# The delta rule stage: fixed places for projection, walk and routing among the steps of a pair

**Trace summary.** The page is one execution under the profiler, slowest core; times in us unless marked ns, Lnnn a source line. Parts: engine busy times, 40 slices in busy tenths (PEclk is TensorE's granted clock), DMA queues, the critical chain, the costliest instruction groups (busy, mean ns, idle before and its releaser), DMA issues. The chain is left out here.

```text
span 4327.9 us, 62549 instructions
## 1 busy us (share of the span) xinstructions
PE 3362.0 (78%) x23189; PEld 2350.7 (54%) x23196; DVE 2226.4 (51%) x4914; ACT 1719.7 (40%) x4163; POOL 731.4 (17%) x724
## 2 busy tenths in 40 slices
PE   3588888888887788887377777326659999999998
PEld 3356655656665566656266655215534554555554
DVE  5456666566667556665134533704433444544444
ACT  1455655665566566664022211002113433323331
POOL 0000001510002500012402310142310110101110
PEclk6799977898988889986588988658768999999999
DMA  4200000400001400001388834257640000000000
GB/s 134 90 16 16 21 6 26 161 21 14 13 11 31 156 16 21 16 7 45 131 248 266 270 127 140 67 175 245 227 151 16 20 25 25 11 20 21 20 16 15
DMA packets 230106, 330.71 MB, mean 76 GB/s; under 512 B 34352, under 2 KB 154800, under 8 KB 229424
## 3 DMA queue, kind: packets, MB, share of 16 engines
q1 hardware_dynamic: 188080, 234.29, 16.9%
q0 software_dynamic: 22528, 67.26, 4.3%
q10 hardware_dynamic: 19200, 25.17, 1.6%
HBM read 224.68 MB, written 101.97 MB: 75 GB/s over the span
## 5 line engine op out<-in xcount | busy, mean ns | idle before, releaser
L523 PE MATMUL banks<-s_d_xT,s_w_qkvg 128*128 128x512 f32 x640 | 356.8, 686 | 24.6 <-DMA s_d_xT<-xnT 17.9
L2320 ACT ACTIVATE s_g_pT<-banks 128x1536 f32<-128x1536 f32 (+1 forms) x96 | 153.0, 1594 | 451.6 <-PE banks L2208 451.6
L616 DVE SCALAR_TENSOR_TENSOR s_d_kq<-banks,s_conv_w,s_d_kq 128x511 f32<-128x511 f32 (+2 forms) x384 | 286.3, 747 | 45.3 <-ACT s_d_kq L568 34.9
L2284 DVE TENSOR_REDUCE s_g_nmax<-banks 128x4 f32<-128x512 f32 (+3 forms) x128 | 188.0, 1490 | 192.4 <-PE banks L2192 192.4
L839 ACT ACTIVATE s_d_X<-s_d_Xc 32x256 f32<-32x256 f32 x320 | 131.9, 412 | 267.9 <-DVE s_d_Xc L870 192.9
L2633 PE MATMUL banks<-s_m_we,s_m_tT 128*128 128x512 f32 x512 | 233.9, 602 | 3.4 <-DVE s_m_x L2696 3.2
L1561 PE MATMUL banks<-s_q_xsT,s_q_w 128*128 x1008 | 169.0, 294 | 65.7 <-DMA s_q_w<-w12p 47.2
L1561 PEld LDWEIGHTS banks<-s_q_xsT,s_q_w 128*128 128x128 f32 x1008 | 160.8, 206 | 95.8 <-issue 81.9
L1471 PE MATMUL banks<-c_ident,s_q_xs 128*128 128x128 f32 x256 | 49.1, 341 | 208.1 <-DMA s_q_xs<-xs 199.4
L523 PEld LDWEIGHTS banks<-s_d_xT,s_w_qkvg 128*128 128x128 f32 x640 | 125.5, 215 | 142.3 <-issue 126.6
L809 ACT ACTIVATE s_d_TB<-banks 32x256 f32<-32x256 f32 x512 | 190.6, 372 | 16.3 <-PE banks L747 11.7
(11 more groups left out here) (367 smaller groups left out, 7871.2 us busy)
## 6 DMA issues: line engine op xcount, KB each, us to landing
s_q_w<-w12p SPq DMA_DIRECT2D x252, 257.0 KB, 4.3
s_q_xs<-xs SPq DMA_DIRECT2D x32, 516.0 KB, 5.2
s_q_acc<-xs SPq DMA_DIRECT2D x32, 512.0 KB, 4.4
s_r_xT<-xfT SPq DMA_DIRECT2D x12, 1024.0 KB, 6.2
s_r_work<-xf SPq DMA_DIRECT2D x24, 512.0 KB, 3.9
og<-s_d_o SPq DMA_DIRECT2D x16, 512.0 KB, 3.1
s_b_og<-og SPq DMA_DIRECT2D x8, 1024.0 KB, 9.2
s_x_in<-x SPq DMA_DIRECT2D x8, 512.0 KB, 4.6
```

The source lines that it names most:

```text
L523: ins = e.matmul(bk[6 + j % 2][:], w[:, par, c, self.COL[what] + h * P:self.COL[what] + (h + 1) * P], xT[:, c, :], start=(c == 0), stop=(c ...
L616: e.scalar_tensor_tensor(d[:, a:], bk[6 + j % 2][:, 0:SEQ - a], cw[:, par, k0 + 3 - a:k0 + 4 - a], d[:, a:], ALU.mult, ALU.add).then_inc(s ...
L2284: e.tensor_reduce(self.nmax[:, t, :].rearrange("p (k d) -> p k d", k=4)[:, :, 16], psum[:, 0:4, a:a + (t + 1) * P], AX.X, ALU.max, negate= ...
L2320: e.activation(self.pT[c][:], psum[:, 0:4, 0:self.COLUMNS[c]], ACT.Exp).then_inc(self.exped, 1)
```

**Starting point.**

| what | before |
|---|---|
| device time, median of 3 (range) | 4325.72 us (4314.11 to 4337.37) |
| profiled execution: its own time | 4329.82 us |
| profiled execution: span | 4327.9 us |
| granted TensorE clock, mean | 0.85 |
| busy share PE, DVE, ACT, POOL | 78%, 51%, 40%, 17% |
| first and last start of the projections' matmuls (L523) | 150.2 and 1898.6 us |

**Task.**

```python
q = _l2norm(_causal_dw_conv_silu(x @ Wq, conv_q))   # 4 taps, then SiLU; k the same
v = _causal_dw_conv_silu(x @ Wv, conv_v)            # not normalised
def step(state, inp):                               # for each token, per head
    q_t, k_t, v_t, a_t, b_t = inp
    retained = jnp.einsum('bhvk,bhk->bhv', state, k_t)
    rk = retained[..., None] * k_t[:, :, None, :]
    vk = v_t[..., None] * k_t[:, :, None, :]
    state = a4 * (state - b4 * rk) + b4 * vk
    return (state, jnp.einsum('bhvk,bhk->bhv', state, q_t))
out = out * rms * o_norm_w * jax.nn.silu(x @ Wg)
```

**Modification.** The three generators get fixed places. `PROJECTION`, `WALKS` and `ROUTES` say after which step of a pair how many of their steps come: none after steps 0, 1, 2 and 4, one of each after step 3. The projection's ten items (matmul, tap 0, taps 1 to 3) are three steps apart and not two, and a call's projection has 52 steps. A pair's state walk comes wholly in the pair after it.

The sums of squares are made in another way. Before, k and q were both turned by TensorE, ScalarE squared each 128x128 block with an accumulated sum, and VectorE made the decayed keys. After, k alone is turned; ScalarE squares a tile's four heads in one instruction and makes the decayed keys by four scaled copies; VectorE reduces the squares. For q, GpSimd squares a head's 128x512 and TensorE multiplies the squares, as weights, by one column of ones.

```diff
@@ -431,7 +431,13 @@
     ITEMS = [("v", 0), ("v", 1)] + [(n, h) for h in range(H) for n in "kq"]
-    STEPS, ITEM, GATE, VALUE, TURN = 50, 2, 22, 26, 30
+    STEPS, ITEM, GATE, VALUE, TURN = 52, 2, 30, 34, 38
+    PROJECTION = {3: 1, 5: 2} | {k: 3 for k in range(7, 30, 4)} | {k: 1 for k in range(9, 30, 4)}
+    WALKS = ({3: 1, 5: 1} | {k: 1 for k in (6, 9, 10, 13, 14, 17, 18, 21, 22, 25)}, {3: 1, 5: 1, 29: 3} | {k: 1 for k in (6, 9, 10, 13, 14, 17, 18, 21, 22, 25, 26, 27, 28)})
+    ROUTES = {3: 1, 5: 1, 29: 2} | {k: 1 for k in (6, 9, 10, 13, 14, 17, 18, 21, 22, 25, 26)}
     def __init__(self, g, routes):
@@ -449,7 +455,8 @@
         self.vT = sb("d_vT", [P, 2, SEQ])
-        self.square, self.sums = sb("d_square", [P, 2, H, P]), sb("d_sums", [P, 2, TPB * H])
+        self.square, self.sums = sb("d_square", [P, 2, H, P]), sb("d_sums", [P, TPB * H])
         self.norm, self.inv2, self.eq = sb("d_norm", [P, TPB * H]), sb("d_inv2", [P, TPB * H]), two("eq", [P, TPB * H])
@@ -475,6 +482,7 @@
         self.tap0, self.silu, self.gate_made, self.v_made, self.norm_root = (sem(n) for n in ("tap0", "silu", "gate_made", "v_made", "norm_root"))
         self.tap, self.scaled, self.kdec_made = (sem(n) for n in ("tap", "scaled", "kdec_made"))
         self.k_squared, self.q_squared, self.v_scaled, self.gate_weighted = (sem(n) for n in ("k_squared", "q_squared", "v_scaled", "gate_weighted"))
+        self.k_summed, self.q_summed = (sem(n) for n in ("k_summed", "q_summed"))
         self.G, self.E_made, self.KQ, self.M_made, self.D_made = (sem(n) for n in ("G", "E_made", "KQ", "M_made", "D_made"))
@@ -501,16 +509,16 @@
                 e.dma_start(self.kd[par][:].rearrange("p k t h -> p k (t h)"), D["kinds"][par, :, :, ds(b * TPB, TPB)].rearrange("p k t h -> p k (t h)")).then_inc(self.kd_in[par], 16)
             yield
-    def at(self, u, first, count):
-        j = (u - first) // 2
-        return j if (u - first) % 2 == 0 and 0 <= j < count else None
+    def at(self, u, first, count, apart=2):
+        j = (u - first) // apart
+        return j if (u - first) % apart == 0 and 0 <= j < count else None
     def project_tensor(self, e, n):
         g, bk, par = self.g, self.g.bank, n % 2
         xT, w, vT, kq = self.xT, self.w, self.vT, self.kq[n % 3]
         for u in range(self.STEPS):
-            j, q, r, t = self.at(u, self.ITEM, 10), self.at(u, self.GATE, 2), self.at(u, self.VALUE, 2), self.at(u, self.TURN, 2 * TPB)
+            j, q, r, t = self.at(u, self.ITEM, 10, 3), self.at(u, self.GATE, 2), self.at(u, self.VALUE, 2), self.at(u, self.TURN, TPB)
             if j is not None:
                 what, h = self.ITEMS[j]
                 if j == 0:
@@ -518,7 +526,7 @@
                 if j >= 2:
                     e.wait_ge(self.tap, 3 * (10 * n + j - 1))
                 elif n:
-                    e.wait_ge((self.q_squared, self.kdec_made)[j], 4 * n)
+                    e.wait_ge((self.scaled, self.kdec_made)[j], 4 * n)
                 for c in range(KC):
                     ins = e.matmul(bk[6 + j % 2][:], w[:, par, c, self.COL[what] + h * P:self.COL[what] + (h + 1) * P], xT[:, c, :], start=(c == 0), stop=(c == 1))
                 ins.then_inc(self.projected, 1)
@@ -542,21 +550,28 @@
                         ins = e.transpose(bk[7 - r][:, (t2 % 2) * 256 + h * P:(t2 % 2) * 256 + (h + 1) * P], vT[:, h, t2 * P:(t2 + 1) * P], g.ident[:])
                 ins.then_inc(self.v_turned, 1)
             if t is not None:
-                t, k = t // 2, t % 2
                 e.wait_ge(self.silu, 10 * n + 10)
                 if t == 0:
-                    e.wait_ge(self.v_made, 2 * n + 1 + k)
+                    e.wait_ge(self.v_made, 2 * n + 1)
                 else:
-                    e.wait_ge((self.kdec_made, self.q_squared)[k], 4 * n + t)
+                    e.wait_ge(self.kdec_made, 4 * n + t)
                 for h in range(H):
-                    ins = e.transpose(bk[7 - k][:, h * P:(h + 1) * P], kq[:, h, k, t * P:(t + 1) * P], g.ident[:])
-                ins.then_inc((self.k_turned, self.q_turned)[k], 1)
+                    ins = e.transpose(bk[7][:, h * P:(h + 1) * P], kq[:, h, 0, t * P:(t + 1) * P], g.ident[:])
+                ins.then_inc(self.k_turned, 1)
+            h = self.at(u, self.TURN + 2, H)
+            if h is not None:
+                if h == 0:
+                    e.wait_ge(self.v_made, 2 * n + 2)
+                e.wait_ge(self.q_squared, 4 * n + h + 1)
+                for t in range(TPB):
+                    ins = e.matmul(bk[6][:, t * H + h:t * H + h + 1], self.square[:, 1].rearrange("p h n -> p (h n)")[:, t * P:(t + 1) * P], g.ones[:, 0:1], start=True, stop=True)
+                ins.then_inc(self.q_summed, 1)
             yield
     def project_scalar(self, e, n):
         g, bk, par, cw = self.g, self.g.bank, n % 2, self.cw
         for u in range(self.STEPS):
-            j, i, q, r, t = self.at(u, self.ITEM + 1, 10), self.at(u, self.ITEM + 5, 9), self.at(u, self.GATE + 1, 2), self.at(u, self.VALUE + 1, 2), self.at(u, self.TURN + 1, 2 * TPB)
+            j, i, q, r, t = self.at(u, self.ITEM + 1, 10, 3), self.at(u, self.ITEM + 6, 9, 3), self.at(u, self.GATE + 1, 2), self.at(u, self.VALUE + 1, 2), self.at(u, self.TURN + 1, TPB)
             if j is not None:
                 what, h = self.ITEMS[j]
                 k0 = self.TAP[what] + 4 * h
@@ -582,29 +597,27 @@
                 e.wait_ge(self.v_turned, 2 * n + r + 1)
                 e.activation(self.v[par][:, 2 * r:2 * r + 2], bk[7 - r][:].rearrange("p (t h n) -> p t h n", t=2, h=H), ACT.Copy).then_inc(self.v_made, 1)
             if t is not None:
-                t, k = t // 2, t % 2
-                if n and t == 0:
-                    e.wait_ge(self.scaled, 4 * n)
-                    e.wait_ge(self.norm_root, n)
-                turned, squared = ((self.k_turned, self.k_squared), (self.q_turned, self.q_squared))[k]
-                e.wait_ge(turned, 4 * n + t + 1)
+                e.wait_ge(self.k_turned, 4 * n + t + 1)
                 if 4 * n + t:
-                    e.wait_ge(squared, 4 * n + t)
+                    e.wait_ge(self.k_summed, 4 * n + t)
+                e.activation(self.square[:, 0], bk[7][:].rearrange("p (h n) -> p h n", h=H), ACT.Square).then_inc(self.k_squared, 1)
+                if t == 0:
+                    e.wait_ge(self.kd_in[par], 16 * (n // 2 + 1))
                 for h in range(H):
-                    ins = e.activation(self.square[:, k, h, :], bk[7 - k][:, h * P:(h + 1) * P], ACT.Square, accum_out=self.sums[:, k, H * t + h:H * t + h + 1])
-                ins.then_inc(squared, 1)
-            if u == self.TURN + 18:
+                    ins = e.activation(self.kdec[par][:, t, h, :], bk[7][:, h * P:(h + 1) * P], ACT.Copy, scale=self.kd[par][:, 5, t, h:h + 1])
+                ins.then_inc(self.kdec_made, 1)
+            if u == self.TURN + 11:
                 if n:
                     e.wait_ge(self.v_scaled, n)
                 e.wait_ge(self.scaled, 4 * n + 1)
-                e.activation(self.norm[:], self.sums[:, 0], ACT.Sqrt).then_inc(self.norm_root, 1)
+                e.activation(self.norm[:], self.sums[:], ACT.Sqrt).then_inc(self.norm_root, 1)
             yield
     def project_vector(self, e, n):
         g, bk, par, cw = self.g, self.g.bank, n % 2, self.cw
         me, weights = self.scaled, self.kd[par][:, 2:4].rearrange("p k t h -> p k (t h)")
         for u in range(self.STEPS):
-            j, t = self.at(u, self.ITEM + 2, 10), self.at(u, self.TURN + 2, 2 * TPB)
+            j, t = self.at(u, self.ITEM + 2, 10, 3), self.at(u, self.TURN + 2, TPB)
             if j is not None:
                 what, h = self.ITEMS[j]
                 k0, d = self.TAP[what] + 4 * h, self.dest(n, what, h)
@@ -614,18 +627,19 @@
                     else:
                         e.wait_ge(self.tap, 3 * (10 * n + j) + a - 1)
                     e.scalar_tensor_tensor(d[:, a:], bk[6 + j % 2][:, 0:SEQ - a], cw[:, par, k0 + 3 - a:k0 + 4 - a], d[:, a:], ALU.mult, ALU.add).then_inc(self.tap, 1)
-            if t is not None and t % 2 == 0:
-                t //= 2
-                if t == 0:
-                    e.wait_ge(self.kd_in[par], 16 * (n // 2 + 1))
+            if t is not None:
+                if n and t == 0:
+                    e.wait_ge(self.norm_root, n)
                 e.wait_ge(self.k_squared, 4 * n + t + 1)
-                e.tensor_tensor(self.kdec[par][:, t], bk[7][:].rearrange("p (h n) -> p h n", h=H), self.kd[par][:, 5, t, :, None].broadcast_to((P, H, P)), ALU.mult).then_inc(self.kdec_made, 1)
-            if u == self.TURN + 17:
-                e.wait_ge(self.q_squared, 4 * n + 4)
+                e.tensor_reduce(self.sums[:, H * t:H * t + H], self.square[:, 0], AX.X, ALU.add).then_inc(self.k_summed, 1)
+            if u == self.TURN + 10:
+                e.wait_ge(self.kd_in[par], 16 * (n // 2 + 1))
+                e.wait_ge(self.k_summed, 4 * n + 4)
```

(31 more changed lines are left out.)

**Predicted.** TensorE was taken as fullest, busy 1407 of 1700 us, its idle time set by the pairs' chain. Per call 4 + 2.5 us off, 1.5 + 1 on, over 16 calls some 70 us off: 4255 us, range 4165 to 4360.

**Effect.** Run time went up by 3.4%.

The changed kernel takes 4464.24 us (median of 10 runs, 4455.12 to 4488.39), the kernel before 4324.74 us in the same comparison: a ratio of 1.034, 95% interval 1.0314 to 1.0366, so 139.5 us or 3.4% slower.

The account below looks back on a forecast made before the run.

Parts of the forecast that it names:

- TensorE gains some 1.5 us of work a call: On TensorE, dropping sixteen turns of q (2.4 us) and adding sixteen products by ones (about 4) adds some 1.5 us.
- The clean setup: In the setup, two Exp table loads a call and no gate product between two Exps: 4 us a call off.
- ScalarE's relief: On ScalarE, about 8 us a call given back; copies no longer queue behind squares, 2 to 3 us off.
- The second turn of k that waits for ScalarE: Two turns of k after one step; the second waits for ScalarE's square and copies, about 1 us a call added.
- The empty gaps ahead of a level's transpose: TensorE's wait for VectorE before the next level's transpose, 79 us idle in the stretch, may grow with little filling left.
- The way to the other side: Gaps before transposes double and late GpSimd stops TensorE: 3 us a call longer, 4375 us; chance of slower 0.22.

**Why the prediction was wrong.**

The forecast was 4255 us, a gain of some 70; measured was a loss of 139.5 us, outside its range. The main cause is TensorE's clock, which the sum did not have at all. The new way to form the queries' sums of squares takes sixteen 128-column turns of q from TensorE and puts sixteen one-column products there. Leaving just those turns out of the kernel before, with nothing put in their place, took it from 4322 to 4445.7 us, with the granted clock from 0.88 to 0.79 over the stage and no more idle time on TensorE. Taking the one-column products out gave back 77 us where the new squares stood in the old order of steps, and 64 us in the changed kernel.

An estimate of what the clock cost the changed kernel, from the traces of calls 2 to 15: TensorE's busy time at half clock rose from 27.1 to 45.0 us a call. A turn of four blocks took 0.60 us at full clock and 1.09 at half, so about 0.45 of such time is lost, 8 of the 12.1 us by which a call grew. TensorE's idle time grew by 1.8 us, and the rest is added work. The clock is not all of it: with the queries' squares as four 512-column products the stage had the clock of the kernel before, 0.88, and the kernel still took 4392.2 us, as a call had 3.1 us more idle time than before and more work.

Step by step:

- "TensorE gains some 1.5 us of work a call": this is the step that failed. It priced the turns of q at 2.4 us, as a gain, and the products at 4, by durations at full clock, and took TensorE's time for the sum of its instructions. Taking the turns away cost 124 / 16 = 7.7 us a call, and the products 64 / 16 = 4.0 to 77 / 16 = 4.8 us. So the price of the products was near, and the gain from the turns was a loss. The engine changes between two levels of clock, 1.2 and 2.4 GHz, and what it granted in the second half of a call depended on what TensorE was given there. The products are not what lowers it each time: of the 15 second pairs of the changed kernel that have them, the clock fell 0.3 to 2.5 us behind the first product in seven, and 1.2 to 27.9 us before it in eight.
- The clean setup, put at 4 us a call off: right for the setup itself, and mostly taken back elsewhere. The setups of a call's two pairs got 4.6 us shorter, 29.8 to 25.2 us, and Exp's loads fell to two a call as forecast. But both gate products, one from the second pair's setup and one from the end of the first pair, now stand between the first and the second product of level 1 in the second pair, and that stretch took 11.8 us in place of 5.2. The prediction put nothing for the place they went to. As the first pair is rid of one of them (2.89 us in the kernel before), an estimate from these lengths leaves some 1 us a call of the 4. How much of level 1's growth is clock is not separated.
- The fixed places as such were a gain. With them put into the kernel before, with its own squares, it took 4207.7 us, 120 us less. Of that the tail of the stage is some 50 us, which the prediction did not see. The rest, 4 to 5 us a call, is the size forecast for the setup but did not come from it: the setups took 31.7 us there, and first pairs behind their setup 6.1 us less, with 7.8 us less at half clock. The first gate product had left the first pair there too, which is some 3 of the 6.1.
- ScalarE's relief, put at 2 to 3 us a call: its busy time fell from 70.7 to 66.3 us a call, but no run shows a gain by it. The kernel before with the new squares and no products took 4463.0 us, and the kernel before with its own squares and no turns of q 4445.7 us. TensorE has the same instructions in both, and ScalarE less to do in the first. The 17 us between them are not resolved (ratios 1.0294 to 1.039 and 1.0249 to 1.0305), and the first also has its turns of k closer together.
- The second turn of k that waits for ScalarE, put at 1 us a call: right in kind, too small. Moving the turns four steps apart gave 37 us (2.3 a call) with the products in place and 46 us (2.9 a call) without.
- The empty gaps ahead of a level's transpose: they grew little, from 5.5 to 6.4 us a call. The way to the other side that the prediction named, those gaps doubled and a late GpSimd, was not what happened; TensorE's wait for GpSimd's squares ahead of the products was 9.3 us in 1700.

Two readings were off without deciding anything: a call of the kernel before took 118.3 us, not 112, and the terms of the sum make 4.0 us a call, 64 in all.

The account for the changed kernel, from 4325 us: places -120; turns of q gone, +124 at the old places; the new chain +17 there; products +64; the two turns of k together +37 to +46. That is +122 to +131 of 139.5 measured. It is not closed by that. That the turns of q weigh as much at the new places as at the old is taken over, not run: the changed kernel with turns apart and no products was 146 us slower than the fixed places alone, and 124 + 17 = 141 would fill that. But the two kernels differ in more, and the gate products in level 1 could be some 33 us of it, by the lengths of setups and level 1. How the 146 us are shared stays open.

Of the Trainium skill, "TensorE: Matmul & The Clock Gate", section "What's actually happening", says that the gate follows how busy TensorE has been recently. A clock that falls when work is taken off fits that, but the busy time of the profile does not tell it: in the second half of second pairs of the kernel without turns of q TensorE was busy for 85 to 99% of each tenth, and the clock was low for 70 to 93% of it. The same page, section "Part 4: PE-mode transpose", says that a transpose does not count as busy for the gate in the way a matmul does. Here the measurement speaks against it: with sixteen transposes of 128 columns fewer a call, the clock in the stage fell from 0.88 to 0.79.

**What to carry to other kernels.**

Where the granted clock moves between its two levels within a stage, price a change of TensorE's work by a run, not by the durations in the rows: work taken off, or wide work replaced by one-column products, can slow all that stands near it. Four products of 512 columns in place of sixteen of one column cost less summed time (6.7 us a call for 10.5), the clock of the stage was 0.88 and not 0.81, and the kernel took 72 us less. Test the halves of a change alone; here one was worth 120 us and the other hid it. When work is moved out of one gap, price the gap that it goes to: here two gate products came to stand in level 1, which went from 5.2 to 11.8 us. And when steps are placed by hand, put nothing between two steps of a chain in an in-order queue that waits for a third engine.

**What the runs showed of the hardware.**

- A kernel became 124 us slower (2.8%) by leaving out work of TensorE alone; the clock carried it: second pairs had 36.9 us at half clock in place of 15.5, and took 58.7 us in place of 53.3.
- A one-column float32 product against 128x128 weights is two instructions of 325 ns in the mean, while their weights load took 307; the 128-column instructions beside it took 307 to 370. At the same clock its one column saved little: the medians in the changed kernel are 352 and 421 ns at half clock, 250 and 273 at full.
- With sixteen one-column products (10.5 us of summed time a call) in the old order of steps a second pair had 45.4 us at half clock, and 32.1 without them; in the changed kernel 40.8 and 37.3. With four of 512 columns in their place (6.7 us) the changed kernel had 22.9.
